# Gated delta-rule layer with a small expert layer: the block solve goes ahead of the second value tile, and the keys' norm between halves of the query's convolution

**Profile.** How to read it: one execution, slowest core, us unless ns; L and a number is a source line. 1 busy time by engine, 2 the same in 40 slices (tenths; PEclk the granted TensorE clock), 3 DMA queues, 4 the chain that set the end, 5 groups by cost and what they waited for, 6 DMA issues and landing times. The chain is left out here.

```text
span 3393.9 us, 66800 instructions
## 1 busy us (share of the span) xinstructions
PE 2832.7 (83%) x22030; PEld 1986.1 (59%) x22030; DVE 2383.1 (70%) x5182; ACT 1901.8 (56%) x4545; POOL 1227.4 (36%) x1544
## 2 busy tenths in 40 slices
PE   5588888888888888888888888888888888889999
PEld 4356666666665666666666656666666666654443
DVE  3577777777777777777777777777777777743222
ACT  1366666666665666666666666666666666631110
POOL 0234444344444444444443444444444444410000
PEclk6689999999999999999999999999999999989999
DMA  2221111221112222111211111211111221110000
GB/s 59 64 46 34 45 45 43 47 46 44 39 42 48 47 46 47 42 39 47 46 46 46 34 44 45 46 46 43 40 43 47 47 47 40 46 68 0 7 6 13
DMA packets 462797, 141.83 MB, mean 42 GB/s; under 512 B 360138, under 2 KB 443338, under 8 KB 457701
## 3 DMA queue, kind: packets, MB, share of 16 engines
q1 hardware_dynamic: 462436, 137.37, 17.1%
HBM read 92.48 MB, written 44.83 MB: 40 GB/s over the span
## 5 line engine op out<-in xcount | busy, mean ns | idle before, releaser
L730 PE MATMUL pp<-hT,wq 128*128 128x512 f32 x1024 | 480.4, 608 | 21.8 <-DVE XI L1255 14.6
L1327 POOL TENSOR_SCALAR ff<-oss,rq 128x2 f32<-128x2 f32 x256 | 107.4, 420 | 816.0 <-ACT t L1014 804.3
L1305 POOL TENSOR_TENSOR XI<-raw,XI 128x512 f16<-128x512 f32 x192 | 222.5, 1159 | 321.0 <-ACT XI L970 318.5
L827 PE MATMUL bk<-S,qk 128*128 128x256 f32 x512 | 179.8, 434 | 173.3 <-DVE S L1205 160.5
L730 PEld LDWEIGHTS pp<-hT,wq 128*128 128x128 f32 x1024 | 188.0, 194 | 230.8 <-issue 173.6
L1226 DVE SCALAR_TENSOR_TENSOR on<-o,ff,zs 128x128 f32<-128x128 f32 x512 | 200.1, 436 | 142.5 <-POOL ff L1333 120.2
L907 ACT ACTIVATE raw<-pp 128x512 f32<-128x512 f32 x256 | 148.8, 594 | 269.5 <-PE pp L730 269.1
L761 PE MATMUL pp<-identity,stash 128*128 128x128 f32 x512 | 114.4, 384 | 179.1 <-ACT stash L912 179.1
L859 PE MATMUL pp<-wz,hT 128*128 128x256 f32 x1024 | 252.8, 391 | 0.0
L1066 DVE SCALAR_TENSOR_TENSOR qk<-raw,cw,qk 128x1024 f32<-128x1024 f32 x192 | 246.7, 1285 | 6.8
L1066 DVE SCALAR_TENSOR_TENSOR stash<-raw,cw,stash 128x1024 f32<-128x1024 f32 x192 | 246.7, 1285 | 6.8
(11 more groups left out here) (205 smaller groups left out, 7035.8 us busy)
## 6 DMA issues: line engine op xcount, KB each, us to landing
stash<-gate_rows SPq DMA_DIRECT2D x32, 1024.0 KB, 5.2
n_rows<-stash SPq DMA_DIRECT2D x128, 256.0 KB, 2.2
wq<-in_wqkv SPq DMA_DIRECT2D x32, 512.0 KB, 3.3
wz<-in_wz SPq DMA_DIRECT2D x32, 256.0 KB, 3.6
wo<-in_wo SPq DMA_DIRECT2D x32, 256.0 KB, 4.2
block_inverses<-WH SPq DMA_DIRECT2D x64, 128.0 KB, 1.8
NB<-n_rows SPq DMA_DIRECT2D x32, 128.0 KB, 3.1
Tw<-block_inverses SPq DMA_DIRECT2D x256, 16.0 KB, 2.8
```

The costliest lines, as they stand in the source:

```text
L730: last = mm(ps[:], wq[a][:, kt, co:co + HD], hT[:, kt, at:at + BLK], start=(kt == 0), stop=(kt == KT - 1))
L827: mm(bk[:, 0:256], qk[b][:, 1, c * CH:(c + 1) * CH], S[:], start=True, stop=True).then_inc(s_afull, 1)
L1305: g_.tensor_tensor(blocks(XI[l - 1], size, 0, 1, 0), XF[g].rearrange("p u (q e) -> p u q e", e=size), blocks(XI[l - 1], size, 0, 0, 0), AL ...
```

**Starting point.**

| what | value |
|---|---|
| median of three runs | 3389.22 us (3382.05 to 3392.86) |
| the profiled execution's own time | 3395.71 us, span 3393.9 us |
| TensorE matmul | 2832.7 us busy, 83% of the span |
| VectorE | 2383.1 us busy, 70% |
| ScalarE | 1901.8 us busy, 56% |
| GpSimd | 1227.4 us busy, 36% |
| one half, from its first VectorE decay step to the next one's | about 89 us |

**Computes.**

```python
qkv = silu(causal_conv1d(qkv, conv_w, taps=4))        # q, k, v of each head
q, k = rmsnorm(q) * HD**-0.5, rmsnorm(k) * HD**-0.5
q = q * HD**-0.5
g = cumsum(g)                                         # inside a chunk
decay = where(tril, exp(g[:, None] - g[None, :]), 0)
M = where(stril, (k * beta) @ k.T * decay, 0)
T = solve_triangular(eye + M, eye, lower=True)
v_c, k_cumdecay = T @ (v * beta), T @ (k * beta * exp(g))
# then a scan over the chunks
attn = (q_i @ k_i.T) * decay_i
v_new = v_i - k_cumdecay_i @ state
out_i = (q_i * exp(g_i)) @ state + attn @ v_new
state = state * exp(g_last) + (k_i * exp(g_last - g_i)).T @ v_new
```

**Modification.** The arithmetic stays the same. The order of steps changes on all four engines; `TT16` gets a buffer of its own (paid for by putting `PR` into a free part of `raw[0]` and `NB` into `onT`); the query's convolution is made in two halves of 512 tokens; the decay is made in two groups of eight units.

```diff
     "pe":
         "Ba.0 P.k Bb.0 P.q Bc.0 Ba.1 R.0 R.1 Bb.1 Z.0 Bc.1 P.v0 Ba.2 S.q K.0 K.1 Bb.2 Z.1 Bc.2 KK.0 Ba.3 KK.1 KK.2 "
-        "Bb.3 KK.3 Bc.3 P.v1 Ba.4 V.0 V.1 Bb.4 V.2 Bc.4 Z.2 V.3 Ba.5 O.0 Bb.5 Z.3 Bc.5 O.1 Ba.6 Bb.6 X.1.0 Bc.6 "
+        "Bb.3 KK.3 Bc.3 P.v1 Ba.4 Z.2 Bb.4 Bc.4 O.0 Ba.5 Bb.5 Z.3 V.0 V.1 Bc.5 V.2 V.3 O.1 Ba.6 Bb.6 X.1.0 Bc.6 "
     "act":
-        "gates Ba.0 P.k Bb.0 P.q conv.k Bc.0 Ba.1 R.0 R.1 Bb.1 Z.0 conv.q decay P.v0 Ba.2 K.0 K.1 Bb.2 conv.v0 Bc.1 "
-        "Z.1 Ba.3 KK.0 Bb.3 KK.1 Bc.2 P.v1 KK.2 Bc.3 conv.v1 Ba.4 V.0 V.1 Bb.4 V.2 Z.2 D V.3 Ba.5 Bc.4 Bb.5 KK.3 "
-        "O.0 Bc.5 Ba.6 Bb.6 X.1.0 O.1 Bc.6 Z.3 Ba.7 X.1.1 M.1.0 Bb.7 X.2.0 M.1.1 Bc.7 M.2.0 X.2.1 O.2 O.3 X.3.0 "
+        "gates Ba.0 P.k Bb.0 P.q conv.k Bc.0 Ba.1 R.0 R.1 Bb.1 conv.q.0 Z.0 conv.q.1 decay.0 P.v0 decay.1 Ba.2 K.0 "
+        "K.1 Bb.2 conv.v0 Bc.1 Z.1 Ba.3 KK.0 Bb.3 KK.1 Bc.2 P.v1 KK.2 Bc.3 Z.2 Ba.4 Bb.4 KK.3 D O.0 Bc.4 Ba.5 Bb.5 "
+        "Z.3 conv.v1 V.0 V.1 Bc.5 V.2 V.3 O.1 Ba.6 Bb.6 X.1.0 Bc.6 Ba.7 X.1.1 M.1.0 Bb.7 X.2.0 M.1.1 Bc.7 M.2.0 "
     "dve":
-        "Ba.0 decay conv.k Bc.0 Ba.1 conv.q Be.0 Bc.1 norm_k Ba.2 conv.v0 cols Bc.2 KK.0 Ba.3 KK.1 S.q KK.2 KK.3 "
-        "Be.1 Be.2 Bc.3 conv.v1 Ba.4 D Bc.4 Ba.5 Be.3 Be.4 Bc.5 Ba.6 X.1.0 Bc.6 Ba.7 X.1.1 Be.5 M.1.0 X.2.0 Be.6 "
+        "Ba.0 decay.0 conv.k Bc.0 Ba.1 conv.q.0 norm_k.0 conv.q.1 norm_k.1 decay.1 Be.0 Bc.1 Ba.2 conv.v0 cols Bc.2 "
+        "KK.0 Ba.3 KK.1 S.q KK.2 KK.3 Be.1 Be.2 Bc.3 Ba.4 D Bc.4 Ba.5 conv.v1 Be.3 Bc.5 Be.4 Ba.6 X.1.0 Bc.6 Ba.7 "
     "pool":
-        "Bc.0 norm_k Bc.1 KK.0 Bc.2 zero.0 I.0 cols KK.1 KK.2 Bc.3 zero.1 Bc.4 I.1 KK.3 X.1.0 Bc.5 Bc.6 X.1.1 "
+        "Bc.0 norm_k Bc.1 KK.0 Bc.2 zero.0 I.0 cols KK.1 KK.2 Bc.3 zero.1 KK.3 Bc.4 I.1 X.1.0 Bc.5 Bc.6 X.1.1 X.2.0 "
...
+CONV = {("k",): (0, 0, SEQ), ("q", 0): (TAPS, 0, BLK), ("q", 1): (2 * TAPS, BLK, SEQ), ("v0",): (3 * TAPS, 0, SEQ),
+        ("v1",): (4 * TAPS, 0, SEQ)}
...
-            TT16 = vT.bitcast(F16).rearrange("p r (u i) -> p r u i", i=P)
+            TT16 = sb2("TT16", [P, 2, UNITS, P], F16)
...
-            NB = sb2("NB", [P, BS * BS])
-            PR = sb2("PR", [P, 512])
+            PR = raw[0][:, TAPS + GU * 64:]
+            NB = onT[:, 0, 0:BS * BS]
...
-                        for g in range(NG):
-                            act.wait_ge(s_diff, h.A(2, g + 1))
-                            t = gb[:, g * GU:(g + 1) * GU, :]
-                            nc.scalar.activation(t, t, ACT.Exp).then_inc(s_dec, 1)
+                        act.wait_ge(s_diff, h.A(2, s[1] + 1))
+                        t = gb[:, s[1] * GU:(s[1] + 1) * GU, :]
+                        nc.scalar.activation(t, t, ACT.Exp).then_inc(s_dec, 1)
...
                     elif kind == "O":
+                        if i == 0 and h.a:
+                            act.wait_ge(s_wh, h.A(2, 2))
...
-                    elif kind == "norm_k":
-                        dve.wait_ge(s_sqr, h.A(2, 2))
+                    elif kind == "norm_k" and s[1] == 0:
+                        dve.wait_ge(s_sqk, h.A(1, 1))
                         v.tensor_reduce(ssk[:], sqr[0].rearrange("p (c d) -> p c d", d=HD), AX_X,
                                         ALU.add).then_inc(s_kn, 1)
                         dve.wait_ge(s_kn, h.A(3, 1))
                         v.tensor_scalar(ssk[:], ssk[:], HD * EPS_RMS, None, ALU.add).then_inc(s_kn, 1)
+                    elif kind == "norm_k":
                         dve.wait_ge(s_kp, h.A(1, 1))
...
                     elif kind == "zero":
-                        else:
-                            f = ("V", 3)
-                            pool.wait_ge(full[h.bank(f)], h.nth(f))
-                            t = vT.rearrange("p r n -> p (r n)")
+                        t = (Tw[:].rearrange("p u i -> p (u i)"), TT16[:].rearrange("p z u i -> p (z u i)"))[s[1]]
```

More of the change, by code:

```diff
@@ L80 @@
     "act":
[4 rows of a table removed]
[4 rows of a table added]
     "dve":
[3 rows of a table removed]
[3 rows of a table added]
     "pool":
-        "Bc.0 norm_k Bc.1 KK.0 Bc.2 zero.0 I.0 cols KK.1 KK.2 Bc.3 zero.1 Bc.4 I.1 KK.3 X.1.0 Bc.5 Bc.6 X.1.1 "
-        "X.2.0 Bc.7 X.2.1 X.3.0 X.3.1",
+        "Bc.0 norm_k Bc.1 KK.0 Bc.2 zero.0 I.0 cols KK.1 KK.2 Bc.3 zero.1 KK.3 Bc.4 I.1 X.1.0 Bc.5 Bc.6 X.1.1 X.2.0 "
+        "Bc.7 X.2.1 X.3.0 X.3.1",
 }
@@ L108, in bank_fills @@
             "Z": [step], "O": [step], "Y": [step]}.get(step[0], [])
+CONV = {("k",): (0, 0, SEQ), ("q", 0): (TAPS, 0, BLK), ("q", 1): (2 * TAPS, BLK, SEQ), ("v0",): (3 * TAPS, 0, SEQ),
+        ("v1",): (4 * TAPS, 0, SEQ)}
+NCONV = TAPS * len(CONV)
+RAW_FREE = {"k": -TAPS, "q": 0, "v0": TAPS, "v1": 3 * TAPS}
 class Half:
@@ L127, in steps @@
             first = [s for s in found if s[0] not in ("gates", "decay")]
-            at = first.index(("conv", "q")) + 1
+            at = max(i for i, s in enumerate(first) if s[:2] == ("conv", "q")) + 1
             return first[:at] + [s for s in found if s[0] in ("gates", "decay")] + first[at:]
@@ L486, in build @@
         s_silu2 = sem("silu_done")
-        s_sqr = sem("squares_ready")
+        s_sqk = sem("k_squares_ready")
+        s_sqq = sem("q_squares_ready")
         s_col = sem("col_steps")
@@ L550, in build @@
             gb = stash[:, 0].rearrange("p (u i) -> p u i", i=P)
-            raw = [sb2(f"raw{i}", [P, TAPS - 1 + SEQ]) for i in range(2)]
+            raw = [sb2(f"raw{i}", [P, TAPS + SEQ]) for i in range(2)]
             vT = stash[:, 1].rearrange("p (r n) -> p r n", r=RATIO)
-            TT16 = vT.bitcast(F16).rearrange("p r (u i) -> p r u i", i=P)
+            TT16 = sb2("TT16", [P, 2, UNITS, P], F16)
             XF = [raw[g][:, 4:4 + GU * 64].rearrange("p (u i) -> p u i", u=GU) for g in range(NG)]
             sqr = [N16[:, g].bitcast(F32).rearrange("p u i -> p (u i)") for g in range(2)]
-            NB = sb2("NB", [P, BS * BS])
             causal = sb2("causal", [P, P])
             W = sb2("W", [P, BS * BS])
-            PR = sb2("PR", [P, 512])
+            PR = raw[0][:, TAPS + GU * 64:]
             XR = sb2("XR", [P, 64])
@@ L563, in square @@
             def square(t, offset, *dims):
-                return bass.AP(t[:].tensor, t[:].offset + offset, [t[:].ap[0], *[list(d) for d in dims]])
+                t = t if t is NB else t[:]
+                return bass.AP(t.tensor, t.offset + offset, [t.ap[0], *[list(d) for d in dims]])
             zs = [sb2(f"zs{i}", [P, 2, RATIO * HD]) for i in range(2)]
             onT = sb2("onT", [P, RATIO, BLK])
+            NB = onT[:, 0, 0:BS * BS]
             wq = [sb2(f"wq{i}", [P, KT, 4 * HD]) for i in range(2)]
@@ L645, in blocks_step @@
                     sp.wait_ge(s_nst, h.A(64, 64))
-                    sp.dma_start(NB[:].rearrange("p (k r) -> p k r", r=BS),
+                    sp.dma_start(NB.rearrange("p (k r) -> p k r", r=BS),
                                  bass.AP(n_dram.tensor, 0, [[BS * P + BS, UNITS * NB_], [P, BS], [1, BS]])
@@ L733, in step @@
                     elif kind == "S":
-                        pe.wait_ge(s_sqr, h.A(2, 2))
+                        pe.wait_ge(s_sqq, h.A(1, 1))
                         if h.later:
@@ L748, in step @@
                         ps, done = fill(h, s)
-                        pe.wait_ge(s_silu2, h.A(4, 1))
+                        pe.wait_ge(s_silu2, h.A(5, 1))
                         for j in range(4):
@@ L756, in step @@
                         ps, done = fill(h, s)
-                        pe.wait_ge(s_silu2, h.A(4, 4))
+                        pe.wait_ge(s_silu2, h.A(5, 5))
                         for j in range(2):
@@ L895, in step @@
                         if i >= 2 or h.later:
-                            act.wait_ge(s_conv, h.A(16, 4 * i - 4))
+                            act.wait_ge(s_conv, h.A(NCONV, RAW_FREE[s[1]]))
                         if i == 0:
@@ L901, in step @@
                                 act.wait_ge(half_done["pe"], h.before())
-                        if i == 2 and h.later:
-                            act.wait_ge(s_ttf, h.A(2, 0))
                         for hf in range(2):
@@ L909, in step @@
                         i = TILES.index(s[1])
-                        act.wait_ge(s_conv, h.A(16, 4 * i + 4))
+                        base, lo, hi = CONV[s[1:]]
+                        act.wait_ge(s_conv, h.A(NCONV, base + TAPS))
                         t = {"k": qk[a][:, 1, :], "q": qk[a][:, 0, :], "v0": vT[:, 0, :], "v1": vT[:, 1, :]}[s[1]]
-                        nc.scalar.activation(t, t, ACT.Silu).then_inc(s_silu2, 1)
-                        if i == 1:
+                        nc.scalar.activation(t[:, lo:hi], t[:, lo:hi], ACT.Silu).then_inc(s_silu2, 1)
+                        if s[1:] == ("q", 1):
                             if h.later:
                                 act.wait_ge(half_done["pe"], h.before())
-                            act.wait_ge(s_silu2, h.A(4, 2))
```

(35 more changed lines are left out.)

**After the run.** Run time went up by 8.7%.

| kernel | median us | ratio to before, 95% interval |
|---|---|---|
| before | 3389.34 (3382.05 to 3392.86) | |
| changed | 3683.82 (3675.42 to 3689.36) | 1.0868 [1.0853, 1.0883] |

Each median is of four runs. The changed kernel is 294 us slower, 9.5 us in each of the 31 halves in which both stages run. The prediction had the direction, and an eighth of the size (37 us).

A forecast was written before the change was run, and what follows sets the result against it. The prediction took TensorE's waits for VectorE, with the solve D and what follows it, to bound each half's end. Its sum, 2.3 - 1.0 = +1.3 us in 31 halves, about 40 us, gave 3426 us (range 3325 to 3465).

The forecast's parts named there:

- The front: Front of each half: TensorE waits about 2 us longer for the state, VectorE's 1.77 us wait goes; counted as zero.
- The solve's lead of 2.5 us: Rear of a half: solve D starts near 1572.5 instead of 1575.0, ends near 1580.8, 2.5 us earlier.
- The rear: From the solve's end to first level X: state, convolution, Silu, turns; X near 1594.8 against 1592.5, +2.3 us.
- The 1 us expected back at the first step M: At the first step M: the transposed inverses are already there, so about 1 us of waiting goes away.
- The last line of the sum: Whole kernel: 2.3 - 1.0 = +1.3 us in each of 31 halves, slower by about 40 us, 3426 us expected.
- The other side: Rear turns overlap better, X starts as inverses land, 2.5 us earlier: 3312 us; chance of over 0.3% faster 0.33.

**Why the prediction was wrong.**

**The main cause.** The new order of the lists. VectorE's list put work that was not yet needed ahead of the update of the state, for which TensorE waits, in two places: in the front of a half the keys' scaling and the second decay group, in the rear the whole solve. And it put the convolution of the second value tile behind the solve, where it lengthened the chain to the first level X. With all four lists as before and the new buffers kept, the kernel took 3428.1 us, so 256 of the 294 us come from the order. With only the state's update moved ahead of the keys' scaling and the second decay group it took 3556.0 us, 128 less than the changed kernel; with only the rear of the lists as before, 3570.6 us, 113 less. The other 42 us stay with the buffers, the halves of the convolution and a weaker wait of GpSimd; 11 of them came back when GpSimd waited again for the second value tile's convolution, and the rest wasn't followed up.

**Part of the loss is TensorE's clock.** The same products were busy 2960.6 us in place of 2832.7. With the changed lists, but products that nobody reads in TensorE's waits, the kernel took 3537.8 us, 146 less, at a mean granted clock of 0.965 in place of 0.899. That is no measure of the clock's share of the 294 us, as the fillers also gave back time that the kernel before loses behind waits of its own: without them TensorE was busy 2755 us, less than in either kernel. The share stays open. It overlaps with the 256 us of the order, since the old order leaves TensorE waiting less.

**The front was counted as zero. This step failed.** The prediction saw that decay of group 1 comes ahead of the state's update (step Bc.1), and that TensorE would wait about 2 us longer for the state, and set that off against the 1.77 us that VectorE no longer waits for the keys' root. But the two aren't on one line: the old wait was VectorE's, the new one of 2.88 us is TensorE's, and TensorE's turn leads to the first products of the keys (step KK.0). Measured over 16 halves, the first products with the new state (step Ba.2) came 1.3 us later and KK.0 3.0 us later. The rest of those 3.0 us is the lower clock: one pair of windows has a granted clock of 0.62 against 0.83 for the same products, and with the waits filled KK.0 came 2.5 us earlier though Ba.2 began no earlier. Moving the state ahead, alone, brought 128 us.

**The solve's lead of 2.5 us was right as a mechanism and gone by the time it counted.** The solve does start as soon as the blocks land. With the front's loss it ended 0.4 us later than before. With the state's update moved ahead in the front it ended 2.9 us earlier, and X was still 4.8 us later than in the kernel before.

**The rear was recognised and undersized. This step failed too, in its size.** The prediction had the chain: the state behind the solve, then the convolution, Silu, the transposes, the turns, X; 14.0 us from the solve's end to X, against 9.2 us. Measured from the solve's last operation, it went from 9.6 to 17.8 us: +8.2 us in place of +4.8. Three terms of the sum account for it in one traced half. Behind the convolution the prediction had only Silu; in the trace the gating of an output (step Be.3, 1.0 us) and ScalarE's step Z.3, which waits for Be.3, stand between them, so that the transposes start 2.6 us after the convolution ends, not 1. The turns from the first transposes (V.0) to X take 7.5 us, not 6.5, with the transposes at the lower level, 1.97 us for eight where eight later ones take 1.04. And from the solve's end to the convolution it is 2.4 us, not 1.7, in part as the pair of products behind the new wait takes 1.22 us in place of 0.70. When the waits were filled, solve to X took 16.1 us. When 3.2 us of the convolution were taken out, the whole kernel became 115 us shorter, so its full length is on that chain, as the prediction said.

**The 1 us expected back at the first step M was 0.2 us.** From the first level X to the first step M it was 4.25 us on average in the kernel before and 4.02 us in the changed one: the transposed inverses had landed about half a microsecond before M before, and 8.7 us before it now, so there was hardly a wait to remove.

**The clock was left out.** All durations in the prediction's sum were taken as they stood in the kernel before. That holds only while TensorE's waits stay as they are.

**The last line of the sum.** 1.3 us in each of 31 halves are 40 us, which gives 3429 us; the prediction wrote 3426. With the measured 294 us this changes nothing.

**The other side.** X starting as soon as the inverses land was the way to be faster. In the kernel before X nearly did so: it started 0.8 us after the last load of the inverses had landed, on average over the halves in the middle of the run. In the changed kernel it started 9.0 us after it. The inverses wait, as the prediction said.

**What to carry to other kernels.**

In engines that work strictly down a list, ask of each moved step not how long it takes but who waits for what stands behind it; two words of VectorE's list, moved, were worth 128 us here. A wait turned into work on one engine doesn't cancel a wait that appears on another. And price a new wait of TensorE with the slower products behind it: read them from a place in the trace where the engine has waited as long before, and test with harmless products in the wait, after checking in the trace how long those last. For the share of a loss, fill the waits of the kernel before as well: its products may run slowly too.

**What the runs showed of the hardware.**

Adding useless products made the changed kernel faster: 146 us, with 11 products more in each half, at a mean granted clock of 0.965 instead of 0.899. About twice as many gave 0.979 and made it 40 us slower, as they outlasted the waits. A product of 512 fp32 columns stands as two passes in the trace, about 0.44 us each.

VectorE's operation with two tensor inputs slowed from 1,285 to 1,559 ns on average over both value tiles' convolutions when GpSimd was let to work beside the second one. In one traced half three such operations took 5.62 us in place of 3.92, while GpSimd's two subtractions beside them took 3.24 us where one alone takes 1.16 us. That the two engines contend where the VectorE instruction has two inputs in on-chip memory is what the Trainium skill states ("GPSIMD Engine Reference", section "1. Specifications"). The trace agrees, and its records look like turns: in that stretch the two engines' operations end alternately, each 1.0 to 1.1 us behind the other's, about the time that one takes alone (1.3 and 1.2 us).

GpSimd's memset follows the count of elements: 3.51 us for 4,096 of 16 bits, 1.81 us for 2,048 of 32 bits in each partition, the same bytes.
